# Softmax sums inverted in PSUM and spread by selection matmuls, in a decoder layer on one core

### What is the reference?

```python
attn = jax.nn.softmax(scores, axis=-1)
out = jnp.einsum('bhqk,bhkd->bhqd', attn, v)
out = out.transpose(0, 2, 1, 3).reshape(b, n, H * HD)
return out @ Wo.T + bo
```

### What does the change do?

The reciprocal is taken of the whole bank M (128x512, PSUM) into SBUF, and four matmuls with constant 0/1 matrices `sel` copy row 32g + c to all 32 rows of group g, one matmul for each chunk. The window of ones is filled beyond its first rows so that no row of M is zero; the selection ignores those rows. ScalarE's copy of M, the two sets of transposes and the widening are gone. `invert_sums` waits for the last value product itself.

```diff
             def spread_sums(b, n):
 
+                pe.wait_ge(rinv_ready, at(b, 2, n + 1))
                 for c in range(CC):
-                    for t in range(TT):
-                        if c == 0 and t < 2:
-                            pe.wait_ge(wide_ready, at(b, 4, 2 * n + t + 1))
-                        if c == 0 and t >= 2:
-                            pe.wait_ge(wide_copied, at(b, 4, 2 * n + t - 1))
-                        last = nc.tensor.transpose(accs[c][:, t * P:(t + 1) * P], wide[:, t, c * P:(c + 1) * P], identf[:, :])
-                    last.then_inc(spread_done, 1)
+                    mm(accs[c], lhsT=sel[:, c, :], rhs=zsum, start=True, stop=True).then_inc(spread_done, 1)
 
             def project_out(b, n):
                 dst = out_banks[n % TT]
                 if n == TT - 1:
                     pe.wait_ge(k2_ready, at(b, 1, 1))
+                if n % TT == 0:
+                    pe.wait_ge(o_taken, at(b, 8, n + CC))
...
                 project_k2(b)
-                turn_sums(b, 0)
                 spread_sums(b, 0)
...
                 values(b, ATT_STEPS - 1)
-                turn_sums(b, 1)
                 spread_sums(b, 1)
...
             def take_out(b, n):
 
                 act.wait_ge(pv_done, at(b, ATT_STEPS, KINDS * (n + 1) if n < CC else SELF_STEPS + n - CC + 1))
-                if n % CC == CC - 1:
-                    copy(zsum, M[:, :]).then_inc(z_taken, 1)
                 copy(attnT[:, n % CC, :], O[:, :]).then_inc(o_taken, 1)
...
             def invert_sums(b, n):
 
-                dve.wait_ge(zt_done, at(b, 2, n + 1))
-                sums_ = T[:, 0].rearrange("p (t h k) -> p t h k", t=TT, h=2 * PAIRS)[:, :, :, 0:CC]
-                v.reciprocal(rinv[:, :, :, :], sums_.rearrange("p t h c -> p t c h")).then_inc(rinv_ready, 1)
-
-                for t in range(2):
-                    dve.wait_ge(rinv_ready, at(b, 2, n + 1))
-                    v.tensor_copy(wide[:, t, :].rearrange("p (h d) -> p h d", h=H),
-                                  bc(rinv[:, t, :, :].rearrange("p c h -> p (c h)"), 2, [P, H, HD])).then_inc(wide_ready, 1)
+                dve.wait_ge(pv_done, at(b, ATT_STEPS, SELF_STEPS if n == 0 else ATT_STEPS))
+                v.reciprocal(zsum, M[:, :]).then_inc(rinv_ready, 1)
...
             link(v.tensor_scalar(ones[:, CC - 1:CC], ones[:, CC - 1:CC], 1.0, None, ALU.add))
+
+            link(v.tensor_scalar(ones[:, 2 * CC - 1:HD + CC - 1], ones[:, 2 * CC - 1:HD + CC - 1], 1.0, None, ALU.add))
+            for c in range(CC):
+                link(v.tensor_copy(sel[:, c, :].rearrange("p (h k) -> p h k", k=HD),
+                                   identf[:, :].rearrange("p (h k) -> p h k", k=HD)[:, :, c:c + 1]
+                                   .to_broadcast([P, 2 * PAIRS, HD])))
```

More of the change, by code:

```diff
@@ L219, in decoder_layer @@
         qk0 = actT[:, 0:2]
-        wide = vp[:, TT * D:2 * TT * D].rearrange("p (t f) -> p t f", t=TT)
         k2T = sb("k2T", [P, CC, LKV])
@@ L236, in decoder_layer @@
         nmaxT = sb("nmaxT", [P, N], BF16)
-        rinv = sb("rinv", [P, TT, CC, 2 * PAIRS])
+        sel = sb("sel", [P, CC, P])
         stats = sb("stats", [P, 6])
@@ L290, in decoder_layer @@
         rot_in = [sem("rot_in0"), sem("rot_in1")]
-        proj_done, a_done, nmt_done, s_done, pv_done, zt_done = (sem(n) for n in (
-            "proj_done", "a_done", "nmt_done", "s_done", "pv_done", "zt_done"))
+        proj_done, a_done, nmt_done, s_done, pv_done = (sem(n) for n in (
+            "proj_done", "a_done", "nmt_done", "s_done", "pv_done"))
         spread_done, oproj_done, xt_done, kv2_done, q2_done = (sem(n) for n in (
@@ L296, in decoder_layer @@
         qk0_ready, v_ready, k2_ready, p_ready = sem("qk0_ready"), sem("v_ready"), sem("k2_ready"), sem("p_ready")
-        nmt_ready, o_taken, z_taken, xt_ready, q2_ready = (sem(n) for n in (
-            "nmt_ready", "o_taken", "z_taken", "xt_ready", "q2_ready"))
+        nmt_ready, o_taken, xt_ready, q2_ready = (sem(n) for n in (
+            "nmt_ready", "o_taken", "xt_ready", "q2_ready"))
         qf_ready, sim_ready, gate_ready = sem("qf_ready"), sem("sim_ready"), sem("gate_ready")
@@ L302, in decoder_layer @@
         nparts_ready, rinv_ready = sem("nparts_ready"), sem("rinv_ready")
-        wide_ready, wide_copied = sem("wide_ready"), sem("wide_copied")
         y_ready, xn_ready, v2_ready, hid_ready = sem("y_ready"), sem("xn_ready"), sem("v2_ready"), sem("hid_ready")
@@ L568, in values @@
                 last.then_inc(pv_done, 1)
-            def turn_sums(b, n):
-                pe.wait_ge(z_taken, at(b, 2, n + 1))
-                for t in range(TT):
-                    last = nc.tensor.transpose(T[:, 0, t * P:(t + 1) * P], zsum[:, t * P:(t + 1) * P], identf[:, :])
-                last.then_inc(zt_done, 1)
             def spread_sums(b, n):
+                pe.wait_ge(rinv_ready, at(b, 2, n + 1))
                 for c in range(CC):
-                    for t in range(TT):
-                        if c == 0 and t < 2:
-                            pe.wait_ge(wide_ready, at(b, 4, 2 * n + t + 1))
-                        if c == 0 and t >= 2:
-                            pe.wait_ge(wide_copied, at(b, 4, 2 * n + t - 1))
-                        last = nc.tensor.transpose(accs[c][:, t * P:(t + 1) * P], wide[:, t, c * P:(c + 1) * P], identf[:, :])
-                    last.then_inc(spread_done, 1)
+                    mm(accs[c], lhsT=sel[:, c, :], rhs=zsum, start=True, stop=True).then_inc(spread_done, 1)
             def project_out(b, n):
@@ L830, in batch @@
                 last.then_inc(k2_ready, 1)
-                widen_sums(b, 0)
                 silus(DIVIDED)
@@ L848, in batch @@
                 silus(FIRST_CROSS + CC - 1)
-                widen_sums(b, 1)
                 silus(CROSS_DIVIDED)
```

### What did one profiled run look like?

How to read it: one execution, slowest core, us unless ns; L and a number is a source line. 1 busy time by engine, 2 the same in 40 slices (tenths; PEclk the granted TensorE clock), 3 DMA queues, 4 the chain that set the end, 5 groups by cost and what they waited for, 6 DMA issues and landing times.

```text
span 3171.0 us, 47901 instructions
## 1 busy us (share of the span) xinstructions
PE 2887.6 (91%) x16000; PEld 1603.7 (51%) x16000; DVE 2643.7 (83%) x7469; ACT 608.5 (19%) x969; POOL 1160.1 (37%) x1061
## 2 busy tenths in 40 slices
PE   7999989999899998899988999989989899899970
PEld 3664446644466444664456544564446644466430
DVE  5259888898878988799887989879897898878998
ACT  0331023210231113210132101321013210232000
POOL 1005623155322544126440273404633056231565
PEclk9999999999999999999999999999999999999995
DMA  4115844267433674237742475525844168442664
GB/s 153 41 54 191 265 140 128 80 205 246 139 119 113 202 243 126 91 126 230 238 136 69 144 257 187 151 62 175 273 160 140 60 204 277 139 134 86 203 179 123
DMA packets 214517, 498.56 MB, mean 157 GB/s; under 512 B 90000, under 2 KB 91408, under 8 KB 212208
## 3 DMA queue, kind: packets, MB, share of 16 engines
q0 software_dynamic: 150016, 281.21, 29.3%
q1 hardware_dynamic: 64240, 214.08, 19.8%
HBM read 734.14 MB, written 8.39 MB: 234 GB/s over the span
## 4 chain that ended last, share of the span: by engine, by line
PE 69%; DVE 18%; issue 6%; ACT 2%; DMA 2%; POOL 1%; DVEq 0%; SPq 0%; POOLq 0%; ACTq 0%
PE T L656 12%; PE OM L656 12%; PE S L667 12%; DVE nmax L922 4%; PE OM L597 4%; PE OM L625 4%; PE T L625 3%; PE T L597 3%; PE T L433 3%; PE OM L559 3%; DVE rowsG L1056 2%; PE OM L566 2%; DVE y3odd L1076 2%; PE S L533 2%; DVE nmax L917 2%
## 5 line engine op out<-in xcount | busy, mean ns | idle before, releaser
L1277 POOL DMA_INDIRECT rowsG<-table_dram,idx x1024 | 1127.2, 1101 | 1586.9 <-DVE y L1076 702.7
L1056 DVE CUSTOM_DVE_ANT_0 rowsG<-rowsG,x 128x512 f32<-128x512 f32 x1024 | 669.3, 689 | 112.4 <-DMA rowsG<-table_dram,idx 86.9
L667 PE MATMUL S<-ring,qT 128*128 128x512 f32 x1024 | 460.4, 592 | 0.4 <-DVE qT L1171 0.4
L656 PE MATMUL T<-actT,ring 128*128 128x512 f32 x1024 | 450.7, 593 | 0.0
L656 PE MATMUL OM<-actT,ring 128*128 128x512 f32 x1024 | 449.9, 592 | 0.0
L1076 DVE SCALAR_TENSOR_TENSOR y<-rowsG,gvalid,y 128x512 f32<-128x512 f32 x488 | 363.2, 744 | 5.7
L1076 DVE SCALAR_TENSOR_TENSOR y3odd<-rowsG,gvalid,y3odd 128x512 f32<-128x512 f32 x480 | 357.2, 744 | 0.0
L667 PEld LDWEIGHTS S<-ring,qT 128*128 128x128 f32 x1024 | 194.4, 190 | 245.9 <-issue 244.0
L656 PEld LDWEIGHTS OM<-actT,ring 128*128 128x128 f32 x1024 | 194.6, 190 | 244.9 <-issue 244.7
L656 PEld LDWEIGHTS T<-actT,ring 128*128 128x128 f32 x1024 | 193.9, 190 | 242.0 <-issue 241.1
L433 PE MATMUL T<-xT,ring 128*128 128x512 f32 x512 | 234.3, 606 | 15.2 <-DMA ring<-pieces_dram 15.2
(11 more groups left out here) (193 smaller groups left out, 3870.9 us busy)
## 6 DMA issues: line engine op xcount, KB each, us to landing
ring<-pieces_dram SPq DMA_DIRECT2D x336, 512.0 KB, 5.1
rot<-actT SPq DMA_DIRECT2D x128, 128.0 KB, 2.3
rowsG<-table_dram,idx POOLq DMA_INDIRECT x1024, 4.8
xT<-x_feat_dram SPq DMA_DIRECT2D x8, 1024.0 KB, 8.1
xres<-x_tok_dram SPq DMA_DIRECT2D x8, 1024.0 KB, 10.9
out_dram<-y POOLq DMA_DIRECT2D x32, 256.0 KB, 2.7
ctxT<-ctx_feat_dram SPq DMA_DIRECT2D x8, 240.0 KB, 11.7
bo_all<-rows_dram SPq DMA_DIRECT2D x2, 256.0 KB, 5.2
```

The source lines that it names most:

```text
L656: last = mm(gu_banks[k % 2][side], lhsT=w[:, c, (k % 2) * P:(k % 2 + 1) * P], rhs=actT[:, c, :], start=(c == 0), stop=(c == CC - 1))
L667: last = mm(accs[t], lhsT=hid[k % 2][:, t * P:(t + 1) * P], rhs=w, start=(k == 0), stop=(k == CHUNKS - 1))
L1056: return v.tensor_tensor_reduce(out=rowsG[:, g % SLOTS, 0:D], in0=rowsG[:, g % SLOTS, 0:D], in1=x2[:, t, :], scale=1.0, scalar=0.0, op0=AL ...
L1277: g.indirect_dma_start(out=rowsG[:, n % SLOTS, :], out_offset=None, in_=table, in_offset=bass.IndirectOffsetOnAxis(ap=idx[:, t, e:e + 1], ...
```

### How fast was the old version?

| quantity | value |
|---|---|
| time, median of 3 runs | 3170.67 us (3169.25 to 3177.58) |
| time of the profiled execution | 3172.77 us |
| span of the profiled execution | 3171.0 us |
| TensorE (PE) busy | 2887.6 us, 91% |
| VectorE (DVE) busy | 2643.7 us, 83% |
| ScalarE (ACT) busy | 608.5 us, 19% |
| GpSimd (POOL) busy | 1160.1 us, 37% |
| mean granted TensorE clock | 0.977 |
| chain that ended last, by engine | PE 69%, DVE 18%, issue 6%, ACT 2%, DMA 2% |

### What did the forecast say?

The prediction had VectorE end the wait in the junctions and TensorE bound what follows. It counted 1.85 us more in 14 of 16 junctions, 26 us, plus 7 to 17 us of clock, and expected 3202 us, between 3187 and 3220.

### Did it help?

New time over old: 1.0246, so slower.

The changed kernel takes 3249.07 us (median of 4 runs, 3247.58 to 3252.1) against 3170.85 us for the kernel before: 78 us more, a ratio of 1.0246 with a 95% interval of 1.023 to 1.0261. Its profiled execution has a span of 3250.4 us against 3171.0, 79.4 us more. VectorE is busy 38.0 us more (2681.7), TensorE 35.8 us more (2923.4), and the mean granted clock is 0.968 instead of 0.977.

The account below looks back on a forecast made before the run.

Parts of the forecast that it names:

- Who ends the wait: In both junctions VectorE ends TensorE's wait; it was not free earlier, so removing the turned sums doesn't help.
- The reciprocal's price: On VectorE in each junction: 6.3 ns a column, so 512 columns come to about 3.4 us, 2.8 us more.
- The four divisions set the pace after the reciprocal: In the junctions: reciprocal 3.4 us, about 0.65 to the first spread, four divisions 2.48; 6.5 to 6.6 us against 4.71.
- the 0.65: In the junctions: about 0.65 us after the reciprocal to the first spread.
- The clock in the self junctions: TensorE idles near 4 us; if its clock falls, the projection begins at half speed, 7 to 17 us for seven.
- The clock in the cross junctions is paid already: Cross junctions were already granted 0.50 for 3.70 us before the change, so no further clock loss was forecast there.
- The first batch: No deferred rows: self junction hides the reciprocal behind the key projection, gains about 1.5 us; cross loses about half a microsecond.
- Nothing gives the delay back: After the junctions: what follows is bound by TensorE, so the delay is not recovered.
- 26 us from the reciprocal net of a cheaper spread: 1.85 us more from reciprocal start to last division, in 14 of 16 junctions, or 26 us.

### Why was the prediction wrong?

The direction was right, the size was not: forecast 3202 us between 3187 and 3220, measured 3249.07. The forecast's own terms add up to 3195.7 us without the clock and to 3203 to 3213 with it, so 3202 lies just under its own sum. A junction is, in what follows, the stretch from the end of the last value or sum matmul of an attention to the first matmul of its output projection; each of the 8 batches has two, the self and the cross junction.

**The main cause of the measured outcome** is the wide reciprocal on the path, with the f32 spread behind it. The reciprocal takes 3350 ns against 556, and the same delay alone, put into the kernel before, cost 64 us (55 in its profiled execution), against the 78 of the change. The spread in f32 is dearer than the transposes and the widening that it replaced, where the forecast had it cheaper. Neither makes the 78 us alone: with a plain copy in the reciprocal's place 26 us of them remain, and with the spread in bf16 24. The two overlap, as the clock that the long wait lowers is the clock at which the spread runs.

**Who ends the wait: right.** The forecast said that VectorE comes to the reciprocal straight from deferred rows, so that nothing is won by removing the turned sums. That holds from the second batch on. In the changed kernel the reciprocal starts 0.3 us after the key projection ends in the third batch's self junction, as before it started 0.47 us after it, and 2.73 us after the last sum matmul in the cross junction, as before.

**The reciprocal's price: right.** 6.3 ns a column from two durations gave 3.4 us; it measured 3.35. The Trainium skill, page "VectorE: DVE Perf Modes", section "First, the fixed hardware budget", says that the reciprocal is an iterative divide with a repeat count of 8. By that rule a column costs far more than in a copy, and the trace agrees: 3350 ns against 686 ns for a copy of the same bank.

**The four divisions set the pace after the reciprocal: this is the step that failed.** The forecast reckoned 0.65 us to the first spread and then four divisions in 2.48 us, so 6.5 to 6.6 us in all against 4.71. It showed no row for the 0.65. It priced sixteen transposes of 128 columns by their row, but gave the four matmuls of 512 columns no price of their own. In f32 each is two records and takes about 0.86 us at full clock, 3.60 to 3.70 us for four, against 2.36 for the sixteen transposes; VectorE waits for each, 62.5 us in sum. At full clock, with TensorE kept busy by unused matmuls, the first division starts 1.29 us after the reciprocal instead of 0.65 and the four take 3.27 us instead of 2.48, so the distance from the start of the reciprocal to the end of the last division is 7.9 us (900.48 to 908.39); at the clock that was granted it was 9.3 to 10.95 us from the second batch on. With the spread in bf16 the distance was 6.4 to 6.6 us, as forecast. That kernel took 3196.1 us, and that this is close to the 3195.7 us of the forecast's terms without the clock is in part luck, since it does pay for the clock. The price was there to be seen before the change: the gate and up projections issue 1024 matmuls over 512 columns in 8 batches, and each of their two groups on the page has 1024 records in some 450 us, so 0.88 us for one matmul:

```profile
L656 PE MATMUL T<-actT,ring 128*128 128x512 f32 x1024 | 450.7, 593 | 0.0
```

The Trainium skill, page "FP8 and Floating Point Precision", section "TensorE Precision Notes", says that true FP32 takes 4 passes through the array. If one pass is taken for bf16, f32 should take four times as long by that rule, and the trace comes near it: at full clock four f32 matmuls took 3.60 to 3.70 us and four in bf16 1.03, from the first start to the last end, 3.5 times.

**The clock in the self junctions: the mechanism right, the size at the upper end.** The forecast allowed 7 to 17 us. TensorE idled 3.6 to 3.7 us there, the clock fell (to 0.50 in the third batch), and keeping TensorE busy took 15.9 us out of the self junctions.

**The clock in the cross junctions is paid already: wrong in part.** Their spreads took 5.4 to 6.3 us instead of 3.70, and with TensorE busy 17.7 us went out of them. The kernel before paid there too, but less: its sixteen transposes took 2.78 to 3.80 us from the second batch on instead of 2.36, 8.7 us in sum. So about 9 of the 17.7 us are new (an estimate, the difference of the two), as the four matmuls have more to lose there: at the low clock they took up to 6.75 us instead of 3.60 to 3.70, the transposes up to 3.80 instead of 2.36. The spread of the third batch, before and after:

```profile
955.26 3.79 PE L585 MATMUL S<-identf,vp 128*128 128x128 f32 x16 [2.43 <-DVE vp L941]
...
975.89 6.31 PE L572 MATMUL S<-rot,sel 128*128 128x512 f32 x8 [6.14 <-DVE rot L910]
```

The Trainium skill, page "TensorE: Matmul & The Clock Gate", section "What's actually happening", says that the low clock is the default and that activity releases it. The trace agrees: 0.50 behind 6.0 us of idle time, 1.00 in the self junctions when unused matmuls filled the wait.

**The first batch: wrong, at a small price.** The forecast had its self junction gain 1.5 us and its cross junction lose about half a microsecond. Measured were a gain of 0.46 us and a loss of 4.04 us, with the spread at 5.40 us there; with TensorE kept busy the loss was 2.34 us.

**Nothing gives the delay back: right.** The stretches between the junctions changed by -1.3 and +6.1 us.

In sum: forecast 26 us from the reciprocal net of a cheaper spread, and 7 to 17 of clock. Measured in the junctions: with TensorE kept busy they are still 43.6 us longer than in the kernel before, and the low clock adds 33.6 us, 77.2 together. The 8.7 us of low clock that the kernel before pays in its own cross junctions are not taken off from either.

### What carries over to other kernels?

Price the operation that is put in as carefully as the one that is taken out, at its own data type: count how many records the trace has for one issued matmul of that type, and take a column's price from those. Fewer instructions aren't less time: four f32 matmuls over 512 columns took 3.60 us where sixteen f32 transposes over 128 took 2.36. When a wait of TensorE gets longer, add the low clock of the work behind it, and more of it in the stages that already had it if the work there grows. And an operation that is dear for each column, as the reciprocal is (6.3 ns), belongs on the narrowest form of the data, 128x64 here and not 128x512.

### What did the runs show of the hardware?

- An f32 transpose and an f32 matmul are not priced alike. At full clock the sixteen transposes moved 2048 columns in 2.36 us, one record each; the four matmuls moved 2048 columns in 3.60 us, two records each.
- After 3.67 us of idle time TensorE's clock fell in most self junctions, but not in all: with unused matmuls in the cross junctions only, two of seven had their spread in 3.70 us at a granted clock of 1.00.
- A stall of TensorE at the turn of the loop over batches, 1.0 or 4.0 us behind the start of the first matmul after it, with no releaser in the trace. Its total over the six turns, short gaps before that matmul included, was 0 in the kernel before, 4.6 us after the change, 7.9 with the copy for the reciprocal, 8.6, 17.1 and 23.2 with unused matmuls in the self, the cross and both junctions, and 0.3 with the bf16 spread. VectorE has such a stall, 21.6 to 26.8 us, in all the kernels. The Trainium skill, page "Runtime: NRT & Kernel Launch", section "Instruction fetch mechanics", says that a taken branch to a target outside the window forces a fetch before execution can go on. The trace agrees as far as it goes: in each of the 23 stalls over 0.4 us behind the first matmul TensorE started again 1.2 to 1.7 us after a 16 KB packet of the kind `instruction` had landed, and the passage from the first batch into the loop, where no branch goes back, has no stall. No run moved the code alone to show that this is the cause.
- With unused matmuls in both kinds of junction, the gain of 33.6 us there was lost again in the stretch across that turn, which grew by 36.9 us. So an experiment that keeps an engine busy has to be read by stage and not by its total.
